# Attention of two 16-head layers: 64x64 score tiles, feature-major 32-column value tiles, and another memory for deferred heads

## The chip, the cores and the metric

The kernel runs as one program on the 8 cores of one Trainium2 chip. Each core takes 8 of the 64 sequences, 512 tokens, and the cores exchange nothing. A core has five engines with a queue each: PE (TensorE, matmuls), DVE (VectorE), ACT (ScalarE), POOL (GpSimd) and SP (SyncE, which here issues DMAs). They meet only through semaphores. The time is that of the slowest core, in microseconds on the device.

## The reference

`x` (64 sequences x 64 tokens x 256) goes through four cross-attention layers against a context of the same shape, and through two MLPs. Layers 0 and 1 are alike, 16 heads of 16 columns; the change is in these two and in where layer 3 keeps some heads. Layer 0:

```python
a = _layer_norm(audio_kv, ln_gamma, ln_beta)
Q = (hidden_states @ Wq.T).reshape(B, Tt, HEADS, HEAD_DIM).transpose(0, 2, 1, 3)
K = (a @ Wk.T).reshape(B, Ta, HEADS, HEAD_DIM).transpose(0, 2, 1, 3)
V = (a @ Wv.T).reshape(B, Ta, HEADS, HEAD_DIM).transpose(0, 2, 1, 3)
scores = jnp.einsum('bhtd,bhsd->bhts', Q, K) * scale
...
attn = jax.nn.softmax(scores, axis=-1)
out = jnp.einsum('bhts,bhsd->bhtd', attn, V)
out = out.transpose(0, 2, 1, 3).reshape(B, Tt, D)
out = out @ Wo.T
return hidden_states + jnp.tanh(gate) * out
```

Layer 1 normalises `x` first, has biases and no gate, and is followed by an MLP of 1024. Layer 2 attends over 256 channels, layer 3 has 16 heads of 128 columns, and an MLP of 1024 ends the kernel. All is float32.

## The kernel before

The 512 tokens of a core are 8 units (one sequence of 64 tokens) or 4 tiles of 128 tokens (two units); half s of a stage is two tiles. Activations and weights are split into a high and a low part, and each projection is three products (high by high, high by low, low by high), all recorded by one helper (L489). Names: `chain_hi`, `chain_lo` are the parts of the current layer's weights (ACT makes the high part, L1014, DVE the low one, L1328), `kv_hi`, `kv_lo` those of layer 3's key and value weights, `early_store` and `late_store` layer 3's finished keys and values, `c0T` and `cT` the context, `xT` the normalised x.

The stages follow each other: narrow (layers 0 and 1, about 20 to 112 us), mlp0, channel (layer 2), wide0 and wide1 (layer 3 in two halves of its tokens, to about 388), mlp1. Each engine's stream is written by hand. `narrow()` is a loop over 22 slots in each engine's code; layer 0 begins in slot 0 and layer 1 in slot 11, and a slot holds different steps of neighbouring units. A unit of a narrow layer goes

- PE scores: two 128x128 by 128x256 matmuls into one of two score banks (L605). The stationary `q_block` holds the 64 queries twice, in 64 rows each and zeros beside them, so that a score bank has two head halves on its partitions; two banks alternate between units.
- DVE adds the mask's bias (L1433) and takes the maximum (L1437); POOL subtracts it (L1787), ACT takes the exponential (L1102).
- PE turns the probabilities (L615, 4 transposes), ACT copies them out as `probsT` (L1108).
- PE attends (L635): 8 matmuls, one for each pair of heads, stationary 64 columns of `probsT`, moving 34 columns of `v_block`: 2 x 16 value columns and 2 columns of ones, whose product is the softmax's sum.
- For each tile DVE takes the reciprocal of 128x16 sums (L1445) and multiplies (L1447) into `x_norm`, token-major. For each half of a layer PE turns the result (L473), ACT and DVE split it into `headT_hi` (L1116) and `headT_lo` (L1456), PE projects it (L489), DVE adds to x (L1468, L1472), and the next normalisation begins (L1356 to L1371).

Between these steps stand pieces of layer 3's keys and values (`place_pieces`) and splits of weights (`place_splits`), each with its slot in a table. In wide1 the output products (L905) of heads 8 to 15 are left for the gaps behind heads 6, 7 and 8 (`LATE`), "first" or "last" in a gap, as pairs (head, half). Their parts wait in `kv_hi`, `kv_lo`, or for heads 14 and 15 in `cT_hi`, `cT_lo`; the last four key/value pieces (60 to 63) have to be used up before. Behind the last gap PE waits for x to be added to and normalised (L1631, L1371) and turns it (L473) for mlp1.

## Time and profile before

| | before |
|---|---|
| median of 3 runs | 422.8 us (422.02 to 423.32) |
| the profiled execution | 422.4 us |
| its span on the slowest core, core 0 | 420.6 us |
| spans of all cores | 416.7 to 420.6 us |
| mean granted clock of TensorE on core 0 | 0.984 of 2.4 GHz |
| PE busy | 390.3 us (93%), 3938 records |
| DVE, ACT, POOL busy | 247.2 (59%), 234.0 (56%), 138.9 us (33%) |

The span runs from the first to the last instruction of a core; the execution's time has 1.8 us around it. A float32 matmul of the attention leaves two records: 32 score matmuls are 64 records, 128 attend matmuls 256. Busy time of PE is the union of overlapping records, so busy divided by records is what one adds to the queue, and the mean of one record is longer.

### The profile page before, as it was taken

Reading aid. Unit: us, or ns where it says so; the run is one execution under the profiler, and the core shown is the slowest. Engines: PE = TensorE matmul, PEld = TensorE weight load, DVE = VectorE, ACT = ScalarE, POOL = GpSimd, SP = SyncE. Lnnn points to the kernel's source line nnn. Section 1 sums busy time; section 2 is a strip of 40 time slices with the busy share of each in tenths; the row PEclk is TensorE's granted clock in tenths of the full one; section 3 lists DMA queues with packets and bytes.
Section 4 is the critical chain, followed back from the end, with each engine's and each line's share of the span. In section 5 each row is a group of like instructions: output and inputs, shape, how many; then the busy total and the mean of one; then the engine's idle time right before and its main releaser. Section 6 shows DMA issues by size and latency. Waiting matters only on the chain.

```text
span 420.6 us, 9810 instructions; the slowest of 8 cores (416.7 to 420.6 us)
## 1 busy us (share of the span) xinstructions
PE 390.3 (93%) x3938; PEld 340.9 (81%) x3938; DVE 247.2 (59%) x533; ACT 234.0 (56%) x442; POOL 138.9 (33%) x183
## 2 busy tenths in 40 slices
PE   5598999998999999998999999999899999998797
PEld 4587898787899667587989989888679898887797
DVE  6677677594657455745624566348466453864742
ACT  2586744835686554648454554644474454654562
POOL 3284241752041400607640433425273410120300
PEclk9898999999999999999999999999999999999699
DMA  7748031140112310142403303322231011111001
GB/s 154 247 126 226 39 81 71 26 127 2 51 52 86 108 57 2 47 154 84 170 9 119 126 3 126 84 94 76 76 103 51 2 53 50 55 51 51 0 2 51
DMA packets 9997, 32.51 MB, mean 77 GB/s; under 512 B 1312, under 2 KB 3168, under 8 KB 9952
## 3 DMA queue, kind: packets, MB, share of 16 engines
q1 hardware_dynamic: 9952, 31.88, 24.4%
q8 instruction: 32, 0.52, 0.5%
q14 instruction: 13, 0.11, 0.1%
HBM read 30.31 MB, written 0.52 MB: 73 GB/s over the span
## 4 chain that ended last, share of the span: by engine, by line
PE 78%; DVE 8%; ACT 5%; issue 3%; DMA 3%; POOL 2%; SPq 1%; ACTq 0%; POOLq 0%; DVEq 0%
PE bank L489 39%; PE bank L905 9%; PE bank L738 5%; PE bank L858 4%; PE bank L635 3%; PE bank L885 3%; DMA x_norm<-in_xT 3%; PE bank L605 3%; PE bank L793 2%; PE bank L812 2%; PE bank L473 2%; PE bank L871 1%; PE bank L615 1%; DVE chain_lo L1328 1%; ACT chain_hi L1014 1%
## 5 line engine op out<-in xcount | busy, mean ns | idle before, releaser
L1809 POOL TENSOR_TENSOR probs_wide<-exp_wide,inv_sum 128x256 f32<-128x256 f32 x32 | 20.6, 646 | 96.4 <-DVE inv_sum L1615 96.4
L1328 DVE TENSOR_TENSOR chain_lo<-chain_raw,chain_hi 128x1024 fp32r<-128x1024 f32 x28 | 38.0, 1359 | 15.9 <-ACT chain_hi L1014 15.9
L1765 POOL TENSOR_TENSOR kv_lo<-kv_raw,kv_hi 128x256 fp32r<-128x256 f32 x44 | 36.6, 863 | 28.8 <-ACT kv_hi L1020 28.6
L489 PE MATMUL bank<-xT_hi,chain_hi 128*128 128x256 f32 (+1 forms) x148 | 40.7, 358 | 5.3 <-ACT q_wide L1220 1.9
L489 PE MATMUL bank<-xT_lo,chain_hi 128*128 128x256 f32 (+1 forms) x148 | 37.4, 335 | 0.5 <-DVE xT_lo L1385 0.2
L489 PE MATMUL bank<-xT_hi,chain_lo 128*128 128x256 f32 (+1 forms) x148 | 37.2, 334 | 0.0
L1220 ACT ACTIVATE q_wide<-bank,columns 128x512 f32<-128x512 f32 x32 | 22.0, 688 | 25.1 <-PE bank L489 23.6
L1603 DVE TENSOR_REDUCE row_max<-bank 128x4 f32<-128x260 f32 x32 | 13.3, 415 | 37.3 <-PE bank L858 37.3
L1742 POOL TENSOR_TENSOR rstd<-rstd,minus_half 128x2 f32<-128x2 f32 x14 | 10.2, 731 | 75.0 <-DVE rstd L1364 75.0
L1014 ACT ACTIVATE chain_hi<-chain_raw 128x1024 fp32r<-128x1024 f32 x28 | 29.4, 1049 | 7.1 <-DMA chain_raw<-in_chain 6.6
L489 PEld LDWEIGHTS bank<-xT_hi,chain_hi 128*128 128x128 f32 x148 | 24.1, 197 | 9.1 <-issue 7.8
L1226 ACT ACTIVATE exp_wide<-exp_wide 128x260 f32<-128x260 f32 x32 | 13.5, 422 | 32.0 <-DVE exp_wide L1606 31.7
L489 PE MATMUL bank<-kv_hi,cT_hi 128*128 128x256 f32 x128 | 27.2, 294 | 2.5 <-DVE late_store L1342 0.9
L489 PEld LDWEIGHTS bank<-xT_lo,chain_hi 128*128 128x128 f32 x148 | 25.6, 195 | 3.6 <-DVE xT_lo L1385 0.4
L489 PEld LDWEIGHTS bank<-xT_hi,chain_lo 128*128 128x128 f32 x148 | 25.8, 197 | 2.6
L1787 POOL TENSOR_TENSOR probs<-probs,row_max 128x512 f32<-128x512 f32 x16 | 17.7, 1107 | 28.0 <-DVE row_max L1437 28.0
L489 PE MATMUL bank<-kv_hi,cT_lo 128*128 128x256 f32 x128 | 25.7, 283 | 0.0
L489 PE MATMUL bank<-kv_lo,cT_hi 128*128 128x256 f32 x128 | 25.7, 282 | 0.0
L1622 DVE SCALAR_TENSOR_TENSOR head_lo<-bank,columns,head_hi 128x256 fp32r<-128x256 f32 x52 | 21.6, 477 | 6.2 <-ACT head_hi L1242 5.6
L489 PEld LDWEIGHTS bank<-kv_hi,cT_hi 128*128 128x128 f32 x128 | 20.2, 190 | 5.3 <-DVE late_store L1342 1.5
L489 PE MATMUL bank<-cT_hi,kv_hi 128*128 128x512 f32 x64 | 21.8, 421 | 0.0
L1165 ACT ACTIVATE hidden<-bank,columns 128x256 f32<-128x256 f32 x32 | 13.4, 469 | 14.2 <-PE bank L489 14.2
(198 smaller groups left out, 1042.6 us busy)
## 6 DMA issues: line engine op xcount, KB each, us to landing
chain_raw<-in_chain SPq DMA_DIRECT2D x28, 512.0 KB, 3.8
kv_raw<-in_kv SPq DMA_DIRECT2D x11, 768.0 KB, 4.7
contexts<-in_kv SPq DMA_DIRECT2D x5, 768.0 KB, 5.3
v_there<-v_here SPq DMA_DIRECT2D x8, 128.0 KB, 4.5
rows<-in_rows SPq DMA_DIRECT2D x1, 640.0 KB, 6.7
contexts<-in_ctx SPq DMA_DIRECT2D x2, 256.0 KB, 3.2
x_norm<-in_xT SPq DMA_DIRECT2D x1, 512.0 KB, 11.9
early_store<-in_ctxT SPq DMA_DIRECT2D x1, 512.0 KB, 13.8
```

What stands on the lines that cost most here:

```text
L489: mm = pe.matmul(to, stationary(left, k), moving(right, k), start=(n == 0 and k == 0), stop=(n == len(parts) - 1 and k == depth - 1))
L738: mm = pe.matmul(bank[:, first:first + D], left[:, at % HIDDEN_DEPTH, i * HALF + t * P:i * HALF + (t + 1) * P], right[:, (2 * j + i) % 4, ...
L858: mm = pe.matmul(score_banks[0][HALVES[t % 2], at:at + KEYS], q_wide[:, h % 2, t * P + j * SEQ:t * P + (j + 1) * SEQ], key_store(u)[:, h % ...
L905: mm = pe.matmul(wide_out_banks[s][:, u * D:(u + 1) * D], left[:, t * P:(t + 1) * P], right[:, h % 4, :], start=(h == 0 and u == 0 and k = ...
L1014: nc.scalar.activation(chain_hi[:, b % CHAIN_SLOTS, :], chain_raw[:, b % CHAIN_RAW, :], ACT.Identity).then_inc(chain_high, 1)
L1220: nc.scalar.activation(q_wide[:, h % 2, :], front[0][:, :], ACT.Identity, bias=col(f"bq_w{i}", h)).then_inc(front_read[0], 1)
L1226: nc.scalar.activation(here, here, ACT.Exp, scale=WIDE_SCALE).then_inc(w_exped, 1)
L1328: nc.vector.tensor_tensor(chain_lo[:, at, :], chain_raw[:, b % CHAIN_RAW, :], chain_hi[:, at, :].bitcast(F32), ALU.subtract).then_inc(chai ...
L1622: last = nc.vector.scalar_tensor_tensor(out=of_sequence(low, j), in0=bank.rearrange("p (t n) -> p t n", n=SEQ), scalar=col(f"bias_v_w{i}", ...
L1765: last = nc.gpsimd.tensor_tensor(kv_lo[:, at, part], raw_of(u)[:, part], kv_hi[:, at, part].bitcast(F32), ALU.subtract)
L1787: nc.gpsimd.tensor_tensor(probs[:, at, :, :], probs[:, at, :, :], top, ALU.subtract).then_inc(shifted, 1)
L1809: nc.gpsimd.tensor_tensor(probs_wide[:, h % 2, :, :], exp_wide[:, h % 2, :, 0:SEQ], inv, ALU.mult).then_inc(w_normed, 1)
```

## The change

Both narrow layers are tiled anew, and three neighbouring things are moved.

- Scores go by tile, not by unit: 8 matmuls with a stationary 64 rows x 64 queries of `qT` and 256 moving columns of `k_block`. Row halves go to the two banks, the tile's two units to partition halves. Queries are read into a plain `qT` (2 ACT instructions of 128x256 for a half in place of 4 of 64x256), and nothing has to be zeroed. A score waits until both units of the tile before are read (`biased` of 2n), since a tile fills both banks.
- Attends go by tile: 32 matmuls, stationary 128x32 (a pair's values, or `ones_pair`, ones for each head of a pair), moving 64 columns of `probsT`. 16 give the value sums feature-major, 16 give the softmax's sums, each repeated on the 16 rows of its head. The reciprocal is 128x256, the product is written to `heads`, feature-major, and PE's turn of the heads is gone. `headT_hi`, `headT_lo` are split from `heads`; projecting waits for a new semaphore, `heads_low`.
- POOL sets `ones_pair` in three steps ahead of its first shift; its zeroing of `q_block` goes, DVE's setting of ones in `v_block` too; mask work shrinks from 512 to 256 columns.
- The low parts of weights get slots of their own (`LOW`), layer 1's first key projection goes from slot 3 to 5, its copies and the placing of swapped values move by a slot or two.
- Layer 3's deferred heads 10 to 15 wait in `spare_heads`, over the memory of layer 2, which is done by then. `LATE` and the last four key/value pieces of wide1 are placed anew.

```diff
-PAIR_COLUMNS = 2 * NHD + 2
+PAIR_COLUMNS = 2 * NHD
...
-LATE[6, "first"], LATE[6, "last"] = [(8, 0)], [(8, 1)]
-LATE[7, "first"], LATE[7, "last"] = [(9, 0), (9, 1), (10, 0), (10, 1), (11, 0), (11, 1)], [(12, 0), (13, 0)]
-LATE[8, "first"], LATE[8, "last"] = [(12, 1), (13, 1)], [(14, 0), (15, 0), (14, 1), (15, 1)]
+LATE[6, "first"], LATE[6, "last"] = [(8, 0)], [(9, 0)]
+LATE[7, "first"], LATE[7, "last"] = [(8, 1), (9, 1), (10, 0)], [(11, 0), (12, 0), (13, 0)]
+LATE[8, "first"], LATE[8, "last"] = [(10, 1), (11, 1)], [(14, 0), (15, 0), (12, 1), (13, 1), (14, 1), (15, 1)]
...
-place_pieces(48, "wide1", ["turn", "turn", "late", "last", 2, 3, 5, 6, 8, 9, 11, 12, 13, 14, 15, 17])
+place_pieces(48, "wide1", ["turn", "turn", "late", "last", 2, 3, 5, 6, 8, 9, 11, 12, 15, 17, 21, 22])
...
-place_splits("chain", 2, "narrow", [2, 3, 7, 14, 21])
+place_splits("chain", 2, "narrow", [2, 4, 7, 13, 20], [4, 5, 9, 18, 21])
...
-            if spare_at >= 2 * KV_SLOTS:
-                return cT_hi[:, spare_at - 2 * KV_SLOTS, :], cT_lo[:, spare_at - 2 * KV_SLOTS, :]
-            part = slice(spare_at % 2 * TOK, (spare_at % 2 + 1) * TOK)
-            return kv_hi[:, spare_at // 2, part], kv_lo[:, spare_at // 2, part]
+            if spare_at >= 6:
+                return cT_hi[:, spare_at - 6, :], cT_lo[:, spare_at - 6, :]
+            return spare_heads[:, 2 * spare_at, :], spare_heads[:, 2 * spare_at + 1, :]
...
-            def narrow_score(g, b):
-                n, s = UNITS * g + b, b // 4
-                if b % 4 == 0:
+            def narrow_score(g, t):
+
+                n, s = TILES * g + t, t // HALF_TILES
+                if t % HALF_TILES == 0:
                     pe.wait_ge(*((first_queries_read[s], 1) if g == 0 else (front_read[s], front_use(s, "q1") + 1)))
                     if g == 0 or s == 0:
                         pe.wait_ge(front_read[s], front_use(s, f"k{g}") + 1)
-                if n > UNITS:
+                if n >= TILES:
                     pe.wait_ge(last_keys_read, KT)
-                wait_count(pe, biased, n - 1)
+                wait_count(pe, biased, 2 * n)
                 for m in range(KT):
-                    mm = pe.matmul(score_banks[n % 2][:, m * HALF:(m + 1) * HALF],
-                                   q_block[:, m, b, :, :].rearrange("p h n -> p (h n)"),
-                                   k_block[:, m, b, :, :].rearrange("p h n -> p (h n)"), start=True, stop=True)
+                    for bank, rows_of in zip(score_banks, HALVES):
+                        for half, part in enumerate(HALVES):
+                            b = 2 * t + half
+                            mm = pe.matmul(bank[part, m * HALF:(m + 1) * HALF], qT[rows_of, m, b * SEQ:(b + 1) * SEQ],
+                                           k_block[rows_of, m, b, :, :].rearrange("p h n -> p (h n)"), start=True, stop=True)
                 mm.then_inc(scored, 1)
...
-            def narrow_attend(g, b):
-
-                n, tile = UNITS * g + b, TILES * g + b // 2
-                pe.wait_ge(turned_read, n + 1)
-                if b % 4 == 0:
-                    s = b // 4
-                    pe.wait_ge(ones_set, 2)
+            def narrow_attend(g, t):
+
+                tile = TILES * g + t
+                pe.wait_ge(turned_read, 2 * (tile + 1))
+                if t % HALF_TILES == 0:
+                    s = t // HALF_TILES
+                    pe.wait_ge(ones_set, 3)
                     pe.wait_ge(v_placed, 2 * g + s + 1)
                     pe.wait_ge(front_read[s], front_use(s, f"v{g}") + 1)
-                if n < 4:
-                    pe.wait_ge(first_queries_read[n // 2], 1)
+                if tile < 2:
+                    pe.wait_ge(first_queries_read[tile], 1)
                 wait_count(pe, head_normal, tile - 1)
-                for m in range(KT):
+                for total in range(2):
                     for half in range(2):
-                        for j in range(2):
-                            pair = m * QH + half * 2 + j
-                            mm = pe.matmul(head_banks[tile % 2][HALVES[b % 2], pair * PAIR_COLUMNS:(pair + 1) * PAIR_COLUMNS],
-                                           probsT[:, b % 2, m * 2 + j, half * SEQ:(half + 1) * SEQ], v_block[:, b, pair, :],
-                                           start=True, stop=True)
+                        for m in range(KT):
+                            first = total * HALF + m * P + half * SEQ
+                            for j in range(QH):
+                                pair = m * QH + j
+                                mm = pe.matmul(head_banks[tile % 2][j * PAIR_COLUMNS:(j + 1) * PAIR_COLUMNS, first:first + SEQ],
+                                               ones_pair[:, :] if total else v_block[:, 2 * t + half, pair, :],
+                                               probsT[:, (2 * t + j // 2) % NARROW_DEPTH, m * 2 + j % 2, half * SEQ:(half + 1) * SEQ],
+                                               start=True, stop=True)
                 mm.then_inc(attended, 1)
-
-            def narrow_turn_heads(g, s):
-                pe.wait_ge(head_normal, TILES * g + HALF_TILES * (s + 1))
-                wait_count(pe, front_read[s], front_use(s, f"heads{g}"))
-                transpose_half(front[s], s, x_norm).then_inc(front_full[s], 1)
 
             def narrow_project(g, s):
                 b, hi, lo = chain_weights(f"L{g}", "vo")
-
+                pe.wait_ge(heads_low, 2 * g + s + 1)
...
                 for m in range(KT):
-                    for half, part in enumerate(HALVES):
-                        last = nc.scalar.activation(q_block[part, m, units, half, :],
-                                                    bank[part, m * HALF:(m + 1) * HALF].rearrange("p (b n) -> p b n", n=SEQ),
-                                                    ACT.Identity, bias=col("bq1", m)[part] if g else 0.0)
+                    last = nc.scalar.activation(qT[:, m, part], bank[:, m * HALF:(m + 1) * HALF], ACT.Identity,
+                                                bias=col("bq1", m) if g else 0.0)
...
             def narrow_head_normal(g, t):
 
-                tile = TILES * g + t
-                heads = head_banks[tile % 2][:, 0:PAIRS * PAIR_COLUMNS].rearrange("p (h n) -> p h n", n=PAIR_COLUMNS)
-                inv = inv_heads[:, tile % 2, :].rearrange("p (h j) -> p h j", j=2)
-                dve.wait_ge(attended, UNITS * g + 2 * (t + 1))
-                nc.vector.reciprocal(inv, heads[:, :, 2 * NHD:]).then_inc(head_inverted, 1)
+                tile, bank = TILES * g + t, head_banks[(TILES * g + t) % 2]
+                dve.wait_ge(attended, tile + 1)
+                wait_count(dve, head_normal, tile)
+                nc.vector.reciprocal(inv_heads[:, :], bank[:, HALF:]).then_inc(head_inverted, 1)
                 dve.wait_ge(head_inverted, tile + 1)
-                nc.vector.tensor_tensor(x_norm[:, t, :].rearrange("p (h j n) -> p h j n", j=2, n=NHD),
-                                        heads[:, :, 0:2 * NHD].rearrange("p h (j n) -> p h j n", j=2),
-                                        inv.rearrange("p h (j a) -> p h j a", a=1).broadcast_to([P, PAIRS, 2, NHD]),
-                                        ALU.mult).then_inc(head_normal, 1)
+                nc.vector.tensor_tensor(heads[:, :, t * P:(t + 1) * P], bank[:, 0:HALF].rearrange("p (m n) -> p m n", m=KT),
+                                        inv_heads[:, :].rearrange("p (m n) -> p m n", m=KT), ALU.mult).then_inc(head_normal, 1)
 
             def narrow_heads_low(g, s):
                 dve.wait_ge(heads_high, 2 * g + s + 1)
                 part = slice(s * HALF, (s + 1) * HALF)
-                for m in range(KT):
-                    last = nc.vector.scalar_tensor_tensor(out=headT_lo[:, m, part], in0=front[s][:, m * HALF:(m + 1) * HALF],
-                                                          scalar=col("bv1", m) if g else 0.0,
-                                                          in1=headT_hi[:, m, part].bitcast(F32), op0=ALU.add, op1=ALU.subtract)
-                last.then_inc(front_read[s], 1)
+                if g:
+                    for m in range(KT):
+                        last = nc.vector.scalar_tensor_tensor(out=headT_lo[:, m, part], in0=heads[:, m, part], scalar=col("bv1", m),
+                                                              in1=headT_hi[:, m, part].bitcast(F32), op0=ALU.add, op1=ALU.subtract)
+                else:
+                    last = nc.vector.tensor_tensor(headT_lo[:, :, part], heads[:, :, part], headT_hi[:, :, part].bitcast(F32),
+                                                   ALU.subtract)
+                last.then_inc(heads_low, 1)
...
+            pool.wait_ge(given_low, 4)
+            nc.gpsimd.memset(ones_pair[:, :], 0.0).then_inc(ones_set, 1)
+            for j, part in enumerate(HALVES):
+                pool.wait_ge(ones_set, 1 + j)
+                nc.gpsimd.memset(ones_pair[part, j * NHD:(j + 1) * NHD], 1.0).then_inc(ones_set, 1)
+            pool.wait_ge(ones_set, 3)
```

Three places of the order. The first is PE in layer 1, before: score of a unit, turn and attend of earlier ones.

```order
L605 MATMUL bank<-k_block,q_block 128x256 [waits narrow_biased,last_keys_read]
L605 MATMUL bank<-k_block,q_block 128x256
L615 MATMUL bank<-ident,probs 128x128 [waits narrow_turned_read,narrow_exped]
L615 MATMUL bank<-ident,probs 128x128 x3
L635 MATMUL bank<-v_block,probsT 64x34 [waits front_read0,v_placed,narrow_head_normal,ones_set,narrow_turned_read]
L635 MATMUL bank<-v_block,probsT 64x34 x7
L605 MATMUL bank<-k_block,q_block 128x256 [waits narrow_biased,last_keys_read,front_read1]
L605 MATMUL bank<-k_block,q_block 128x256
```

The same place now, where each score row stands for a tile:

```order
L624 MATMUL bank<-ident,probs 128x128 [waits narrow_turned_read,narrow_exped]
L624 MATMUL bank<-ident,probs 128x128 x3
L615 MATMUL bank<-k_block,qT 64x256 [waits narrow_biased,last_keys_read,front_read1]
L615 MATMUL bank<-k_block,qT 64x256 x7
L646 MATMUL bank<-probsT,v_block 32x64 [waits front_read0,v_placed,narrow_head_normal,ones_set,narrow_turned_read]
L646 MATMUL bank<-probsT,v_block 32x64 x15
L646 MATMUL bank<-probsT,ones_pair 32x64 x16
```

Scores stand at every second slot, eight matmuls for two; attends stand at every second slot too, 32 for 16.

The second is DVE between layer 0's first and second half (slots 8 to 10), before:

```order
L1371 TENSOR_SCALAR x_norm<-x,mean_var,rstd 128x256
L1445 RECIPROCAL inv_heads<-bank 128x16 [waits narrow_attended]
L1447 TENSOR_TENSOR x_norm<-bank,inv_heads 128x256 [waits narrow_head_inverted]
L1342 TENSOR_TENSOR early_store<-bank,kv_shift 128x512 [waits kv_shifted,kv_full]
L1408 TENSOR_SCALAR k_block<-bank,columns,bk_block 128x4x64 [waits bk_ready,last_keys_full]
L1408 TENSOR_SCALAR k_block<-bank,columns,bk_block 128x4x64 x3
L1385 TENSOR_TENSOR xT_lo<-xT,xT_hi 128x2x256 [waits turn_high]
L1445 RECIPROCAL inv_heads<-bank 128x16 [waits narrow_attended]
L1447 TENSOR_TENSOR x_norm<-bank,inv_heads 128x256 [waits narrow_head_inverted]
L1342 TENSOR_TENSOR early_store<-bank,kv_shift 128x512 [waits kv_shifted,kv_full]
L1408 TENSOR_SCALAR k_block<-bank,columns,bk_block 128x4x64 [waits bk_ready,last_keys_full]
L1408 TENSOR_SCALAR k_block<-bank,columns,bk_block 128x4x64 x3
```

The same place now:

```order
L1446 RECIPROCAL inv_heads<-bank 128x256 [waits narrow_head_normal,narrow_attended]
L1448 TENSOR_TENSOR heads<-bank,inv_heads 128x2x128 [waits narrow_head_inverted]
L1344 TENSOR_TENSOR early_store<-bank,kv_shift 128x512 [waits kv_shifted,kv_full]
L1410 TENSOR_SCALAR k_block<-bank,columns,bk_block 128x4x64 [waits bk_ready,last_keys_full]
L1410 TENSOR_SCALAR k_block<-bank,columns,bk_block 128x4x64 x3
L1330 TENSOR_TENSOR chain_lo<-chain_raw,chain_hi 128x1024 [waits chain_high]
L1387 TENSOR_TENSOR xT_lo<-xT,xT_hi 128x2x256 [waits turn_high]
L1446 RECIPROCAL inv_heads<-bank 128x256 [waits narrow_head_normal,narrow_attended]
L1448 TENSOR_TENSOR heads<-bank,inv_heads 128x2x128 [waits narrow_head_inverted]
L1344 TENSOR_TENSOR early_store<-bank,kv_shift 128x512 [waits kv_shifted,kv_full]
L1410 TENSOR_SCALAR k_block<-bank,columns,bk_block 128x4x64 [waits bk_ready,last_keys_full]
L1410 TENSOR_SCALAR k_block<-bank,columns,bk_block 128x4x64 x3
```

The reciprocals have 16 times the elements, and one `chain_lo` has come in between.

The third is PE at the end of wide1, before; bank1 gathers the first half of the tokens, bank3 the second:

```order
L905 MATMUL bank1<-chain_hi,cT_hi 128x256 x2
L905 MATMUL bank1<-chain_lo,cT_hi 128x256 x2
L905 MATMUL bank1<-chain_hi,cT_lo 128x256 x2
L905 MATMUL bank3<-chain_hi,cT_hi 128x256 x2
L905 MATMUL bank3<-chain_lo,cT_hi 128x256 x2
L905 MATMUL bank3<-chain_hi,cT_lo 128x256 x2
L905 MATMUL bank3<-chain_hi,cT_hi 128x256 x2
L905 MATMUL bank3<-chain_lo,cT_hi 128x256 x2
L905 MATMUL bank3<-chain_hi,cT_lo 128x256 x2
L473 MATMUL bank0<-ident,x_norm 128x128 x4
```

The same place now:

```order
L908 MATMUL bank1<-chain_lo,spare_heads 128x256 x2
L908 MATMUL bank1<-chain_hi,spare_heads 128x256 x2
L908 MATMUL bank3<-chain_hi,spare_heads 128x256 x2
L908 MATMUL bank3<-chain_lo,spare_heads 128x256 x2
L908 MATMUL bank3<-chain_hi,spare_heads 128x256 x4
L908 MATMUL bank3<-chain_lo,spare_heads 128x256 x2
L908 MATMUL bank3<-chain_hi,spare_heads 128x256 x4
L908 MATMUL bank3<-chain_lo,spare_heads 128x256 x2
L908 MATMUL bank3<-chain_hi,spare_heads 128x256 x4
L908 MATMUL bank3<-chain_lo,spare_heads 128x256 x2
L908 MATMUL bank3<-chain_hi,spare_heads 128x256 x2
L479 MATMUL bank0<-ident,x_norm 128x128 x4
```

Four products of the second half (24 matmuls) stand behind the last of the first half, where two stood (12 matmuls).

## Rows read from the trace of the kernel before

**Rows 1.** The page's chain that ended last, shares of the span by engine

```profile
PE 78%; DVE 8%; ACT 5%; issue 3%; DMA 3%; POOL 2%; SPq 1%; ACTq 0%; POOLq 0%; DVEq 0%
```

**Rows 2.** Windows of core 0: length, busy PE, PEld, DVE, ACT, POOL, clock, DMA, GB/s

```profile
20.00:110.00 90.00, 84.26 (x686) 74.09 (x686) 62.19 (x122) 56.93 (x108) 39.86 (x42) 0.98 0.29 82
67.08:99.41 32.33, 30.82 (x249) 26.69 (x249) 21.86 (x41) 19.53 (x35) 16.72 (x17) 1.00 0.17 50
32.00:34.00 2.00, 1.09 (x16) 1.01 (x16) 1.97 (x2) 1.94 (x6) 1.47 (x3) 1.00 0.43 49
35.00:38.00 3.00, 3.00 (x14) 2.78 (x14) 1.97 (x3) 0.55 (x1) 1.95 (x1) 0.55 1.00 261
391.00:396.00 5.00, 3.57 (x17) 3.60 (x18) 2.73 (x9) 1.93 (x5) 0.93 (x2) 0.50 0.00 0
```

**Rows 3.** PE's groups of instructions, by form: busy us, mean ns of one

```profile
L605 PE MATMUL bank<-k_block,q_block 128*128 128x256 f32 x64 | 18.3, 411 | 1.8 <-ACT q_block L1063 1.8
L635 PE MATMUL bank<-v_block,probsT 128*64 128x34 f32 x256 | 17.9, 225 | 0.7 <-issue 0.7
L858 PE MATMUL bank<-early_store,q_wide 128*64 128x65 f32 x288 | 13.1, 229 | 0.0
L885 PE MATMUL bank<-probsT_wide,early_store 64*64 64x64 f32 x576 | 10.5, 221 | 0.5 <-ACT probsT_wide L1233 0.5
L473 PE MATMUL bank<-ident,x_norm 128*128 128x128 f32 x56 | 9.0, 283 | 4.9 <-DVE x_norm L1371 3.5 <-DVE x_norm L1447 0.8 <-ACT v_block L1096 0.6
```

**Rows 4.** DVE's groups of instructions, by form

```profile
L1445 DVE RECIPROCAL inv_heads<-bank 128x16 f32<-128x16 f32 x8 | 2.0, 254 | 5.4 <-PE bank L635 5.3
L1615 DVE RECIPROCAL inv_sum<-row_sum 128x4 f32<-128x4 f32 x32 | 5.7, 178 | 1.1
L1562 DVE RECIPROCAL inv_sum<-row_sum 128x2 f32<-128x2 f32 x8 | 1.2, 155 | 0.0
L1447 DVE TENSOR_TENSOR x_norm<-bank,inv_heads 128x256 f32<-128x256 f32 x8 | 3.4, 425 | 0.3
L1433 DVE SCALAR_TENSOR_TENSOR probs<-bank,mask_bias 128x512 f32<-128x512 f32 x16 | 11.0, 687 | 5.0 <-PE bank L605 5.0
L1437 DVE TENSOR_REDUCE row_max<-probs 128x8 f32<-128x512 f32 x16 | 11.0, 686 | 0.5
```

**Rows 5.** DVE in order of time, narrow: start, us, line, operation, idle before

```profile
56.05 1.56 DVE L1371 TENSOR_SCALAR x_norm<-x,mean_var,rstd 128x256 f32<-128x256 f32 x2 [0.82 <-POOL rstd L1742]
...
59.31 1.89 DVE L1408 TENSOR_SCALAR k_block<-bank,columns,bk_block 128x256 f32<-128x256 f32 x4
...
78.07 0.68 DVE L1385 TENSOR_TENSOR xT_lo<-xT,xT_hi 128x512 fp32r<-128x512 f32 x1
...
86.97 1.36 DVE L1422 COPY v_block<-v_there 64x256 f32<-64x256 f32 x2
...
99.61 0.69 DVE L1472 TENSOR_TENSOR x<-bank,x 128x512 f32<-128x512 f32 x1 [1.77 <-PE bank L489]
...
102.45 0.74 DVE L1371 TENSOR_SCALAR x_norm<-x,mean_var,rstd 128x256 f32<-128x256 f32 x2 [0.82 <-POOL rstd L1742]
```

**Rows 6.** PE in order of time, narrow

```profile
67.08 1.13 PE L605 MATMUL bank<-k_block,q_block 128*128 128x256 f32 x4 [0.18 <-ACT q_block L1063]
...
97.89 0.50 PE L489 MATMUL bank<-chain_hi,headT_hi 128*128 128x256 f32 x2 [0.35 <-DVE headT_lo L1456]
...
110.74 0.40 PE L489 MATMUL bank<-chain_hi,headT_hi 128*128 128x256 f32 x2
```

**Rows 7.** PE, then DVE, in order of time, end of wide1

```profile
386.03 0.40 PE L905 MATMUL bank<-chain_hi,cT_hi 128*128 128x256 f32 x2
...
389.86 0.75 PE L473 MATMUL bank<-ident,x_norm 128*128 128x128 f32 x4 [2.25 <-DVE x_norm L1371]
...
386.23 0.69 DVE L1631 TENSOR_TENSOR x<-bank,x 128x512 f32<-128x512 f32 x1 [0.59 <-PE bank L905]
...
389.72 1.22 DVE L1328 TENSOR_TENSOR chain_lo<-chain_raw,chain_hi 128x1024 fp32r<-128x1024 f32 x1
```

131 lines of the change are left out of this document (67 added, 64 removed).

## The prediction

> **What bounds the kernel now.** I read the chain of waits first, then the windows of the narrow stage, the groups of PE and DVE there, and last the order of time at the places where the streams meet. The chain is PE for 78% and DVE for 8% [rows 1]: the kernel is bound by matmuls, so an edit that takes work from PE pays, as long as nothing takes PE's place. In the narrow stage, 20 to 110 us, PE is busy 84.3 of 90 us and DVE 62.2 [rows 2]. PE idles 5.7 us in all; DVE has 28 us to spare over the stage, but not at every point of it.
>
> **What PE gains.** Scores are 18.3 us in 64 records, 0.286 us each; attends 17.9 us in 256 records, 0.070 us each [rows 3]. The new scores are 8 tiles of 8 matmuls, 128 records of the same 256 moving columns. Layer 3's 64x64 matmuls (576 records, 10.5 us, 0.018 us each for 64 columns) show four such tiles at once [rows 3]: by that a score record costs a quarter of 0.286, 128 of them 9.2 us; one after the other they cost 36.6 us. I take 9.2. The new attends are 512 records of 64 columns: at 0.018 us, as four abreast, 9.3 us; at 0.045 us, as the 128x64 matmuls of layer 3 that go two abreast (288 records, 13.1 us) [rows 3], 23 us. Four column groups of 32 fit side by side, so I take 10. The turn of the heads is 16 of 56 records at 0.161 us (9.0 us over 56) [rows 3], 2.6 us. PE thus loses some 9 + 8 + 2.6 = 20 of its 84 us.
>
> **What DVE pays.** Eight reciprocals of 128x16 at 0.254 us become eight of 128x256. No row has one of that size, so I bound it. From below: an elementwise operation over 256 columns takes 0.425 us (L1447). From above: the rows of 2, 4 and 16 columns took 0.155, 0.178 and 0.254 us [rows 4]; 2 to 4 gives 11.5 ns a column, 4 to 16 gives 6.3, 2 to 16 gives 7.1. For 256 columns that is 3.0, 1.8 or 1.95 us. I take R = 1.9 us, between the two that reach to the nearest row, 16 columns. So DVE gets 8 x 1.65 = 13 us more, about 75 of 90 us, and it stands above PE's 64: the bound of the stage changes hands. Whether that is a gain is decided where DVE's stream is a string of work with PE waiting behind it, and there are three such stretches. The multiplication behind it (0.43 us) stays; one reciprocal and its product are R + 0.43.
>
> The Trainium skill, "VectorE: DVE Perf Modes", section "First, the fixed hardware budget", says that a reciprocal runs as an iterative divide with a repeat count of 8. With the 0.96 GHz that its section "Specifications" gives for VectorE, that makes 8.3 ns a column and some 2.25 us, an estimate; six of them in series would put 2.1 us on the sum below. The slopes of rows 4 agree that a column is dear, at 6.3 to 11.5 ns.
>
> **First stretch: from layer 0's normalisation to layer 1's first score.** Before, it runs from 56.05 [rows 5] to 67.08, 11.0 us, and ends on ACT's read of the queries [rows 6]. Now the score needs all of layer 1's key copies on DVE (L1408), and ahead of these stand, in the order shown: normalising 1.56, reciprocal and product, a 128x512 addition, four key copies 1.89, a weight split 1.22 [rows 7] that has moved in, the low part of x 0.68, a second reciprocal and product, an addition, four key copies 1.89 [rows 5]. Additions of 128x512 count 0.69, as the others of that shape. Together 1.56 + 3.78 + 1.22 + 0.68 + 1.38 + 0.86 + 2R = 9.5 + 2R = 13.3 us: +2.3 us. PE's shorter attends can't help, since they stand before and beside this.
>
> **Second: from that score to the end of layer 1's first projection.** Before, 67.08 to 99.4, as the 12 matmuls of a projection from 97.89 [rows 6] take 1.6 us (386.03 to 389.86 less 2.25 is such a dozen) [rows 7]. That is 32.3 us in which PE worked 30.8 and DVE 21.9 [rows 2]: the stretch that PE bounds. Now the low part of x's second half is ready at the old pace, 78.75 - 67.08 = 11.7 us [rows 5], then a projection 1.6, the read of the queries (two of 128x256, 0.8 by L1447's size), a tile's scores (16 records) 1.1: 15.2. From there DVE is the string: four times bias and maximum at 0.687 + 0.686 [rows 4], 5.5; two reciprocals with products, 2R + 0.86; an addition 0.69; placing values 1.36 [rows 5]; low part of the heads 0.85; with R = 1.9 13.1 us. Then the projection, 1.6. Sum 29.9: -2.4 us. Scores in a single buffer cost nothing here, since the next tile's run beside a reciprocal.
>
> **Third: from there to the second projection.** Before 99.4 to 110.74, 11.3 us. Now: x is added from 99.61 and normalised until 103.2 [rows 5], 3.7 us after 99.4; two reciprocals with products, an addition, two low parts (0.69 and 0.85): 6.8 + 2R = 10.6: -0.7 us. The turns of the heads, which PE had to do in between, are gone; x's turn for the MLP lies beside the reciprocals.
>
> **Ahead of 56 us** I count nothing. Gains are half of PE's 17 us and faster reads of queries. Against them: two reciprocals, scores that wait for both units of the tile before, and POOL's three settings of ones ahead of its first shift, for which 0 to 1 us is my allowance. I bound it by 3 us either way: 3 of PE's 8 us could come through, or two more reciprocals' 3.3 could stand in the path.
>
> **End of wide1.** Four half products stand behind the first half's last where two stood, as the order shows; two more are 12 matmuls, 1.6 us. x's first half is thus added 1.6 us sooner than at 386.23, and PE's gap of 2.25 us ahead of turning it shrinks to 0.7 [rows 7]: -1.6 us, while the products themselves are as many as before. The key/value pieces at later steps (15 to 22) are the same matmuls at other places; with nothing in wide1 waiting for them I count nothing, and up to 1 us lost if a head waits for its stored keys. New mask, query and zeroing work lies before 20 us beside DMAs.
>
> **Sum.** +2.3 - 2.4 - 0.7 - 1.6 = -2.4 us. The profiled execution took 422.4 us, 1.8 over its span, and so 420.0; the median of the runs is 0.4 higher, and I put that on top: **420.4 us**. Six reciprocals lie in series, so 0.1 us of R is 0.6 us of the sum. What a measurement can tell from no change is 0.3%: faster is below 421.5, slower above 424.1.
>
> **Rivals.**
> A cheap reciprocal: if it costs like other operations of 256 columns, 0.45 us, the six in series give back 6 x 1.45 = 8.7 us, and the time is about 412. For it: nothing in rows 4 but that L1447 has that price. Against it: the slope over three sizes.
>
> A dear reciprocal: at 3.0 us, the slope of 11.5 ns, the six add 6.6 and the time is 427; half-way, at 2.45 us, they add 3.3, 423.7. It decides from 2.1 us on, where the gain falls under 0.3%. For it: the step from 2 to 4 columns. Against it: the nearer pair, 4 to 16, gives 6.3. By the Trainium skill's repeat count, as estimated above, the time would be 422.5, no change.
>
> Slower by the clock: PE will idle some 25 us instead of 5.7, in gaps of one to four us while DVE works. Rows 2 show what a gap can do: from 32 to 34 us PE worked 1.09 of 2 us, and from 35 to 38 the granted clock was 0.55, near the lower of its levels, 1.2 GHz, though PE was busy all 3 us; at the end, after the gap of 2.25 us, it was 0.50 over 5 us. A fall thus costs PE 1.5 to 2 us where PE is what is waited for. One fall is covered by DVE's surplus; from two more on in the stretches above, it decides: three or four falls give 5 to 7 us, 425 to 427. For it: the gap ahead of layer 1's first score, some 4 us. Against it: DVE sets the pace in the first stretch and the third, so that a slow PE is half hidden. The Trainium skill, "TensorE: Matmul & The Clock Gate", section "HAM oscillation", describes the same: a matmul kernel that waits in every step starts each step cold; the rows agree for the two gaps.
>
> Tiles that don't run side by side: scores 36.6 and attends 23 us in place of 36.2 together make PE 23 us longer, and PE is the bound again: about 443. For it: no row has a 64x64 tile with 256 moving columns or a 32-column tile. Against it: layer 3's two kinds do run side by side.
>
> No change: the narrow stage's sum is within 1 us of nothing by itself, and if PE waits for POOL or ACT at the end of wide1 the 1.6 us don't come: 421.5 to 424.
>
> **Chances.** Forecast 0.45 (own range 418.8 to 422.0; 0.42 of it under 421.5, 0.03 above). Cheap reciprocal 0.10, faster. Dear reciprocal 0.13, 0.05 of it within 0.3%, 0.08 slower. Clock 0.17, 0.03 of it within, 0.14 slower. Tiles in series 0.05, slower. No change 0.10. Faster 0.52, same 0.21, slower 0.27. For 8 in 10 the range runs from 414.5, which takes in up to 3 us saved ahead of 56 us and half of a cheap reciprocal, to 426.5, all but the dearest reciprocal and tiles in series.
>
> **What would show it.** R in the groups of DVE: near 1.9 us. Score records' busy time near 9 us and attends' near 10. First score of layer 1 some 13 us after the normalisation's start, with DVE's key copies ahead of it and no longer ACT. PE's busy share of the narrow stage near 0.7, DVE's above 0.8. The gap ahead of PE's turn at the end of wide1 near 0.7 us. The prediction is wrong if R is under 1.2 us, if the granted clock of the narrow stage falls below 0.9, or if PE still is busy over 80 us there.

## The result, and the profile after

The changed kernel takes 418.27 us, median of 7 runs (417.16 to 420.21), against 422.8 us for the kernel before (421.41 to 423.46, 7 runs): ratio 0.9903, 95% interval 0.9885 to 0.9921, by the ratio some 4.1 us less. The profiled execution took 418.03 us over a span of 416.2 us. First the page of that execution, busy time and chain of waits; the chain answers to [rows 1]:

```profile
PE 376.2 (90%) x4242; PEld 324.0 (78%) x4242; DVE 257.4 (62%) x529; ACT 229.3 (55%) x432; POOL 137.0 (33%) x185
...
PE 65%; DVE 15%; issue 7%; ACT 6%; POOL 3%; DMA 2%; SPq 0%; POOLq 0%; ACTq 0%; DVEq 0%
```

PE's share of the chain has fallen from 78 to 65%, DVE's has risen from 8 to 15%. The windows of core 4, the slowest (length, then busy PE, PEld, DVE, ACT, POOL, granted clock, DMA share, GB/s), answer to the first of [rows 2]:

```profile
20.00:110.00 90.00, 71.69 (x984) 59.22 (x983) 72.65 (x117) 52.75 (x99) 38.15 (x44) 0.94 0.27 81
26.00:29.00 3.00, 3.00 (x16) 2.77 (x15) 0.00 (x0) 2.98 (x6) 3.00 (x5) 0.58 0.40 139
93.00:97.00 4.00, 4.00 (x61) 3.83 (x50) 2.05 (x2) 2.74 (x4) 0.64 (x1) 0.57 0.18 57
```

In the narrow stage DVE now is as busy as PE, and the granted clock falls near 26 and 93 us, where no core of the kernel before lost it. The groups of instructions that are new, by form (busy us, mean ns of one, idle before), answer to [rows 3, 4]:

```profile
L615 PE MATMUL bank<-k_block,qT 64*64 64x256 f32 x128 | 9.2, 402 | 3.3 <-DVE probs L1435 1.2 <-ACT qT L1064 1.1 <-DVE k_block L1399 0.9
L646 PE MATMUL bank<-probsT,v_block 128*32 128x64 f32 x256 | 5.2, 222 | 5.2 <-ACT probsT L1108 3.9 <-issue 1.3
L646 PE MATMUL bank<-probsT,ones_pair 128*32 128x64 f32 x256 | 5.2, 221 | 0.0
L1446 DVE RECIPROCAL inv_heads<-bank 128x256 f32<-128x256 f32 x8 | 14.0, 1749 | 0.0
```

Scores fell from 18.3 to 9.2 us, attends from 17.9 to 10.4; the reciprocals rose from 2.0 to 14.0.

The first turn of probabilities comes at different times on the 8 cores (24.8 to 26.3 us in this kernel, 25.3 to 28.9 before), so one core's times of day say little. The table below has the lengths of stretches in us, each row from one execution, as means over the 8 cores, read from each core's order of time: "start" is the first turn of probabilities; "L0" from there to layer 1's normalisation; "first" from there to layer 1's first score; "second" to the first matmul of layer 1's first projection; "third" to that of the second; "middle" to the end of the last deferred head; "gap" to PE's turn of x for the last MLP; "rest" to the last instruction. All twelve kernels of the experiments are in it. The last three rows are single cores on which the granted clock held at its full level from the first turn to the second projection.

| | start | L0 | first | second | third | middle | gap | rest | sum |
|---|---|---|---|---|---|---|---|---|---|
| before | 26.8 | 27.3 | 11.0 | 30.8 | 13.0 | 276.9 | 2.24 | 30.6 | 418.6 |
| after | 25.5 | 26.1 | 12.9 | 29.2 | 12.5 | 277.6 | 0.84 | 30.4 | 415.0 |
| old_slots | 25.2 | 29.0 | 12.2 | 30.8 | 12.3 | 277.6 | 0.83 | 30.4 | 418.3 |
| all_old_slots | 25.2 | 30.7 | 13.0 | 32.5 | 12.1 | 277.5 | 0.83 | 30.3 | 422.1 |
| before_slots | 27.7 | 30.7 | 11.0 | 31.5 | 12.9 | 276.9 | 2.24 | 30.3 | 423.3 |
| before_key5 | 26.8 | 25.8 | 11.0 | 31.5 | 12.8 | 276.9 | 2.24 | 31.8 | 419.0 |
| before_mask | 26.1 | 28.0 | 11.0 | 30.8 | 13.0 | 276.9 | 2.24 | 30.6 | 418.8 |
| recip16 | 25.1 | 25.3 | 9.6 | 26.0 | 11.0 | 277.5 | 0.83 | 30.6 | 405.9 |
| att2_L0 | 25.2 | 28.0 | 13.3 | 28.9 | 12.9 | 277.6 | 0.83 | 30.4 | 417.1 |
| att2_L1 | 25.1 | 26.2 | 13.0 | 30.6 | 12.8 | 277.5 | 0.84 | 30.3 | 416.3 |
| late_undo | 25.3 | 25.7 | 13.2 | 28.7 | 12.7 | 276.7 | 2.25 | 30.7 | 415.2 |
| low7 | 25.3 | 26.0 | 12.6 | 28.8 | 12.4 | 277.6 | 0.83 | 30.5 | 413.9 |
| low7_act_piece | 25.3 | 25.7 | 12.2 | 32.0 | 12.2 | 277.6 | 0.83 | 30.5 | 416.4 |
| joined | 25.4 | 25.7 | 12.6 | 28.4 | 12.1 | 277.3 | 0.83 | 30.3 | 412.6 |
| before, core 2 | 25.6 | 26.7 | 11.0 | 30.8 | 12.8 | 276.9 | 2.25 | 30.9 | 417.0 |
| after, core 6 | 26.2 | 25.3 | 12.6 | 28.4 | 12.1 | 277.6 | 0.83 | 30.3 | 413.3 |
| recip16, core 0 | 25.0 | 24.8 | 9.7 | 26.0 | 11.0 | 277.5 | 0.84 | 31.2 | 406.1 |

From before to after: start -1.3, L0 -1.2, first +1.9, second -1.6, third -0.5, middle +0.7, gap -1.4, rest -0.2: -3.6 us on the mean of the cores. The spans' maximum fell by more, 4.4 (420.6 to 416.2), as the cores now lie closer together. In before_key5 the rest of 31.8 us comes from cores 0 to 3, whose granted clock in that execution was 0.80 to 0.81 from 400 us on; it says nothing of the edit.

Part of these differences is the clock. On cores that kept it, a stretch of the narrow layers has the same length within 0.05 us from core to core: 12.61 to 12.64 us for the first stretch on five cores of the changed kernel, 13.24 to 13.54 on the three that lost the clock there. From the core of the kernel before that kept it to the one of the changed kernel, L0 is 1.4 us shorter, the first stretch 1.6 longer, the second 2.4 and the third 0.8 shorter. From L0 to the third stretch the clock thus costs the changed kernel 2.4 us on the mean of the cores (80.7 against 78.3 on core 6), and cost the kernel before 0.8.

DVE in the first stretch of the changed kernel, in order of time (start, us, line, operation, idle before), answers to [rows 5]:

```profile
51.78 1.56 DVE L1373 TENSOR_SCALAR x_norm<-x,mean_var,rstd 128x256 f32<-128x256 f32 x2 [0.81 <-POOL rstd L1743]
53.27 1.74 DVE L1446 RECIPROCAL inv_heads<-bank 128x256 f32<-128x256 f32 x1
...
57.79 1.22 DVE L1330 TENSOR_TENSOR chain_lo<-chain_raw,chain_hi 128x1024 fp32r<-128x1024 f32 x1
...
59.53 1.75 DVE L1446 RECIPROCAL inv_heads<-bank 128x256 f32<-128x256 f32 x1
...
62.25 1.89 DVE L1410 TENSOR_SCALAR k_block<-bank,columns,bk_block 128x256 f32<-128x256 f32 x4
```

No row after the first has an idle time in brackets: DVE works without a break to 64.1 us, and the score follows at 65.2. (The rows overlap a little: their sum is 12.9 us, the string lasts 12.4.) PE in the three stretches and at the end answers to [rows 6, 7]:

```profile
62.48 1.05 PE L495 MATMUL bank<-cT_hi,kv_hi 128*128 128x512 f32 x2 [1.60 <-DVE early_store L1344]
...
65.17 1.50 PE L615 MATMUL bank<-k_block,qT 64*64 64x256 f32 x16
...
92.50 0.65 PE L646 MATMUL bank<-probsT,v_block 128*32 128x64 f32 x32 [2.98 <-ACT probsT L1108]
...
94.40 0.78 PE L495 MATMUL bank<-chain_hi,headT_hi 128*128 128x256 f32 x2
...
385.88 0.66 PE L479 MATMUL bank<-ident,x_norm 128*128 128x128 f32 x4 [0.83 <-DVE x_norm L1373]
```

PE waits 2.98 us for ACT ahead of layer 1's third attend; behind that wait a pair of projection matmuls takes 0.78 us where it took 0.50. The last line is the gap of 2.25 us at the end of wide1, now 0.83. Core 6 kept the clock behind the same wait for ACT:

```profile
90.96 0.65 PE L646 MATMUL bank<-probsT,v_block 128*32 128x64 f32 x32 [2.99 <-ACT probsT L1108]
...
92.43 0.50 PE L495 MATMUL bank<-chain_hi,headT_hi 128*128 128x256 f32 x2
```

### The profile page after: what moved, and what is told of

Same layout as the page of the kernel before. It is cut to its first block, busy times and chain, and to the rows that moved or that the text cites. A ratio compares the mean times of both kernels' runs of the same rounds, so it can differ in the third digit from the quotient of the medians.

```text
span 416.2 us, 10398 instructions; the slowest of 8 cores (413.3 to 416.2 us)
## 1 busy us (share of the span) xinstructions
PE 376.2 (90%) x4242; PEld 324.0 (78%) x4242; DVE 257.4 (62%) x529; ACT 229.3 (55%) x432; POOL 137.0 (33%) x185
## 3 DMA queue, kind: packets, MB, share of 16 engines
q1 hardware_dynamic: 9952, 31.85, 25.8%
## 4 chain that ended last, share of the span: by engine, by line
PE 65%; DVE 15%; issue 7%; ACT 6%; POOL 3%; DMA 2%; SPq 0%; POOLq 0%; ACTq 0%; DVEq 0%
PE bank L495 33%; PE bank L908 8%; PE bank L741 6%; PE bank L861 4%; PE bank L888 3%; DVE inv_heads L1446 2%; PE bank L796 2%; PE bank L815 2%; DMA columns<-in_columns 2%; PE bank L874 1%; DVE x_norm L1373 1%; POOL rstd L1743 1%; POOL probs L1788 1%; ACT chain_hi L1017 1%; DVE probs L1435 1%
## 5 line engine op out<-in xcount | busy, mean ns | idle before, releaser
L1766 POOL TENSOR_TENSOR kv_lo<-kv_raw,kv_hi 128x256 fp32r<-128x256 f32 x44 | 36.5, 861 | 28.7 <-ACT kv_hi L1023 28.7
L1330 DVE TENSOR_TENSOR chain_lo<-chain_raw,chain_hi 128x1024 fp32r<-128x1024 f32 x28 | 36.8, 1316 | 13.8 <-ACT chain_hi L1017 13.7
L495 PE MATMUL bank<-xT_hi,chain_hi 128*128 128x256 f32 (+1 forms) x148 | 39.7, 350 | 4.3 <-ACT q_wide L1222 2.5
L1607 DVE TENSOR_REDUCE row_max<-bank 128x4 f32<-128x260 f32 x32 | 13.2, 414 | 37.5 <-PE bank L861 37.5
L1222 ACT ACTIVATE q_wide<-bank,columns 128x512 f32<-128x512 f32 x32 | 22.0, 687 | 25.6 <-PE bank L495 24.2
L495 PE MATMUL bank<-kv_hi,cT_hi 128*128 128x256 f32 x128 | 27.3, 295 | 5.1 <-DVE early_store L1344 1.9
L1228 ACT ACTIVATE exp_wide<-exp_wide 128x260 f32<-128x260 f32 x32 | 13.5, 421 | 32.0 <-DVE exp_wide L1610 31.7
L495 PEld LDWEIGHTS bank<-xT_lo,chain_hi 128*128 128x128 f32 x148 | 25.1, 191 | 4.7 <-DVE xT_lo L1387 1.9
L1788 POOL TENSOR_TENSOR probs<-probs,row_max 128x512 f32<-128x512 f32 x16 | 18.3, 1149 | 31.0 <-DVE row_max L1439 30.9
L495 PEld LDWEIGHTS bank<-xT_hi,chain_lo 128*128 128x128 f32 x148 | 25.1, 191 | 2.6
L495 PE MATMUL bank<-kv_hi,cT_lo 128*128 128x256 f32 x128 | 25.7, 283 | 0.0
L495 PE MATMUL bank<-kv_lo,cT_hi 128*128 128x256 f32 x128 | 25.7, 282 | 0.0
L1034 ACT ACTIVATE early_store<-bank,columns 128x512 f32<-128x512 f32 x18 | 12.3, 685 | 18.0 <-PE bank L495 18.0
```

The lines of the kernel that those rows point to most:

```text
L495: mm = pe.matmul(to, stationary(left, k), moving(right, k), start=(n == 0 and k == 0), stop=(n == len(parts) - 1 and k == depth - 1))
L1222: nc.scalar.activation(q_wide[:, h % 2, :], front[0][:, :], ACT.Identity, bias=col(f"bq_w{i}", h)).then_inc(front_read[0], 1)
L1330: nc.vector.tensor_tensor(chain_lo[:, at, :], chain_raw[:, b % CHAIN_RAW, :], chain_hi[:, at, :].bitcast(F32), ALU.subtract).then_inc(chai ...
L1766: last = nc.gpsimd.tensor_tensor(kv_lo[:, at, part], raw_of(u)[:, part], kv_hi[:, at, part].bitcast(F32), ALU.subtract)
L1788: nc.gpsimd.tensor_tensor(probs[:, at, :, :], probs[:, at, :, :], top, ALU.subtract).then_inc(shifted, 1)
```

## The experiments

The main question was whether DVE's reciprocals stand on the path or beside PE's work; then where the 3.6 us come from, since the trace puts gains in stretches in which I had counted nothing. Each ratio is to the kernel before as measured beside that run (its medians lie from 422.07 to 424.01 us), so runs are set against each other by their ratios. The edits are shown in part; "..." stands for what is left out.

**recip16**: a reciprocal of 16 columns in place of 256, spread over all of them. It leaves out the sums of the other 240 columns.

```diff
-nc.vector.reciprocal(inv_heads[:, :], bank[:, HALF:]).then_inc(head_inverted, 1)
+nc.vector.reciprocal(inv_heads[:, 0:16], bank[:, HALF:HALF + 16]).then_inc(head_inverted, 1)
...
```

> The changed kernel with the reciprocal taken of 16 columns and spread over the 256 (it divides by the wrong head's sums). One reciprocal falls from 1.75 to about 0.25 us. Theory: six of the eight stand in series with the end of the narrow layers, so 6 x 1.5 = 9 us at most, and about 6 us once PE's own work bounds the stretch from layer 1's first score on: 410 to 413 us. Rival: PE still bounds the narrow layers and DVE's longer reciprocals lie beside it: under 2 us, 416.5 or more.

Measured 409.15 us, ratio to before 0.9660 (0.9643 to 0.9678): by the ratios some 10 us less than the changed kernel, by the means of the table 9. Its reciprocals, by form:

```profile
L1446 DVE RECIPROCAL inv_heads<-bank 128x16 f32<-128x16 f32 x8 | 2.0, 251 | 1.4 <-PE bank L646 1.3
```

1.5 us less on each. On the mean the first and the second stretch lose 3.3 and 3.2 us, the third 1.5, and L0 0.8. Part of that is the clock, as the cores that kept it show (core 6 of the changed kernel, core 0 of this one): there the first stretch loses 3.0 us, the full price of two reciprocals, the second 2.4, the third 1.1, L0 0.4, 6.9 in all. The other 2 us of the mean are falls of the clock that went away: between the first turn and the second projection seven cores of the changed kernel have one, and two of this one. So the theory holds, reciprocals in series of which PE's own work hides some (about 6 us); the time went below its 410 to 413 by the clock. The rival (under 2 us) falls.

**att2_L0** and **att2_L1**: every attend of one layer twice, 4.5 us more of PE. The edit for layer 0 (layer 1 has `g == 1`):

```diff
+                for again in range(2 if g == 0 else 1):
-                for total in range(2):
+                    for total in range(2):
```

> The changed kernel with each attend of layer 0 done twice (the same products again): 4 x 1.13 = 4.5 us more of PE, 3.4 us of it ahead of layer 0's first projection. Theory: the stretch ahead of layer 1's normalisation became shorter since PE was its bound before, and PE now has some slack there (five waits of 0.3 to 1.3 us), so about half of the 3.4 us shows: +1 to +2 us. Rival A: PE still bounds it: +3.4 us. Rival B: it is paced by POOL, ACT and DVE, and the gain came from an earlier start alone: under 0.5 us.

> The changed kernel with each attend of layer 1 done twice: 4.5 us more of PE. Theory: DVE is the string from the third tile on, and only the third tile's attends, right ahead of the turn and the first projection, show: +0.5 to +1 us, less if the busier PE keeps the clock up there. Rival: PE bounds layer 1: +3.4 to +4.5 us.

Layer 0 doubled: 421.36 us, ratio 0.9957 (0.9932 to 0.9981), about 2.3 us more than the changed kernel by the ratios. The table has +1.9 in L0 and +0.4 in the first stretch. That is the theory's answer, a little above its upper end; on cores that kept the clock L0 goes from 25.3 to 27.4 us, so 2.2 of the 3.4 us show, and PE paces more than half of L0. Layer 1 doubled: 419.74 us, 0.9927 (0.9902 to 0.9951), about 1 us more; 1.4 in the second stretch, 0.3 in the third. That is the theory's number, but only in part its reason. No core loses the clock ahead of the first projection now, where six cores of the changed kernel did; against cores that kept it there, the second stretch is longer by 2.0 us or more (30.3 to 30.9 for 28.4) and the third by 0.8 (12.84 for 12.06). So 2.8 of the 4.5 us show, more than the one attend ahead of the projection, and the clock gives some of it back. Both rivals (all shows, nothing shows) fall.

**late_undo**: order of deferred heads and last pieces of wide1 as before.

```diff
...
-LATE[8, "first"], LATE[8, "last"] = [(10, 1), (11, 1)], [(14, 0), (15, 0), (12, 1), (13, 1), (14, 1), (15, 1)]
+LATE[8, "first"], LATE[8, "last"] = [(12, 1), (13, 1)], [(14, 0), (15, 0), (14, 1), (15, 1)]
...
-place_pieces(48, "wide1", ["turn", "turn", "late", "last", 2, 3, 5, 6, 8, 9, 11, 12, 15, 17, 21, 22])
+place_pieces(48, "wide1", ["turn", "turn", "late", "last", 2, 3, 5, 6, 8, 9, 11, 12, 13, 14, 15, 17])
```

> The changed kernel with the order of deferred heads (LATE) and the last four key/value pieces of wide1 put back as they were before; the heads stay in channel memory. Theory: PE's gap ahead of turning x for the last MLP goes back from 0.83 to about 2.25 us (+1.4 us), and the 0.7 us that wide1 got longer by comes back, so the kernel takes about 0.7 us more than the changed one, 419.0 us. Rival: wide1's 0.7 us is not from the moved pieces; then +1.4 to 1.6 us, 419.8. Second rival: the gap is filled by something else and nothing changes.

Measured 418.65 us, ratio 0.9895 (0.9872 to 0.9918): not to be told from the changed kernel by its time. The trace can tell: PE's gap is back (core 7),

```profile
387.06 0.66 PE L479 MATMUL bank<-ident,x_norm 128*128 128x128 f32 x4 [2.25 <-DVE x_norm L1373]
```

and the middle is 0.9 us shorter. So in the trace the late heads win 1.4 us and pay 0.9 of it back in wide1: 0.5 us net. That fits the theory's 0.7, less well its rival's 1.4 to 1.6; the times by themselves show neither.

**old_slots**: the slots of the weight splits and of the key projection undone, new tiles and late heads kept; DVE's fold and placing of values stay in their new slots.

```diff
-place_splits("chain", 2, "narrow", [2, 4, 7, 13, 20], [4, 5, 9, 18, 21])
+place_splits("chain", 2, "narrow", [2, 3, 7, 14, 21])
...
-                    elif slot == 5:
+                    elif slot == 3:
                         narrow_key(1, 0)
...
```

> The changed kernel with layer 1's first key projection back in slot 3, its copies in slots 4 to 6 and all weight splits of the narrow stage in the slots of before (high and low part in the same slot: 2, 3, 7, 14, 21). The low part that the changed kernel makes in the stretch ahead of layer 1's first score (1.2 us there) then stands two slots earlier. Theory: PE waits for the weights of that projection again, as it did for 0.9 us, up to 1 us more ahead of layer 0's first projection, but 1.2 us less from layer 1's normalisation to its first score: 418 to 418.5 us, no change as a sum, with these two opposite differences in the trace. Rival: the slots are most of the shorter stretch in layer 0, and the kernel is 1.5 us or more slower.

Measured 422.31 us, ratio to before 1.0003 (0.9989 to 1.0017): the whole gain is gone. The rival, the slots, is right. L0 is 2.9 us longer than in the changed kernel, and the second stretch 1.6 us; the first is 0.7 shorter, for the 1.2 expected. PE, then DVE, on core 7:

```profile
27.83 0.66 PE L624 MATMUL bank<-ident,probs 128*128 128x128 f32 x4
31.52 0.48 PE L495 MATMUL bank<-cT_hi,chain_hi 128*128 128x256 f32 x2 [3.03 <-issue]
...
31.25 0.16 DVE L1551 TENSOR_TENSOR out_bias<-bank,columns 128x1 f32<-128x1 f32 x1
```

PE stands 3.0 us before layer 1's first key projection, though nothing in layer 0 needs it yet, and the scores are queued behind it. The profile names no releaser, but the end of the wait falls on DVE's last read of the fold's bank (31.25 + 0.16 = 31.41), for which the projection waits in the code (`front_read[0]`), and which this kernel had left in the new slot 3. So the experiment mixed two orders, and all_old_slots undoes the rest.

**all_old_slots**: old_slots, and DVE's fold and placing of values in their old slots too.

```diff
-                    if slot == 3:
+                    if slot == 2:
                         channel_fold()
...
-                    if slot in (3, 5):
-                        place_swapped_values(0, slot // 4)
+                    if slot in (2, 5):
+                        place_swapped_values(0, slot // 3)
...
```

> As old_slots, and DVE's folding of layer 2's weights and its placing of swapped values back in slots 2, 5, 12 and 15 as well. In old_slots PE's first key projection of layer 1 waited 3.0 us until 31.5, just when DVE had folded (it ends at 31.4; the fold's bank is the projection's), and the fold had been left in its later slot there. Theory now: that wait was made by the half-undone slots, so with all slots old it shrinks to 1 us or so, L0 is some 27 us in place of 29.0, the second stretch stays at 30.8 (its weight split is back), and the kernel takes about 420.3 us, ratio 0.994 to 0.996: the tiles and the late heads are then worth some 2 us, the slots some 2. Rival: the projection waits as long in any case (for its weights), L0 stays near 29 us and the kernel at 422, no gain without the slots.

Measured 425.47 us, median of 10, ratio to before 1.0039 (1.0023 to 1.0055): tiles and late heads in the old order are slower than the kernel before, by 0.4%. My theory (0.994 to 0.996) falls, its rival holds and more than holds. (The table's 422.1 against 418.6 is a larger difference; its row of the kernel before is of another round, and beside this run that kernel took 424.01 us.) PE, then DVE, in L0, and DVE, then PE, in the second stretch, on core 5:

```profile
31.80 0.79 PE L495 MATMUL bank<-cT_hi,chain_hi 128*128 128x256 f32 x2 [3.65 <-DVE chain_lo L1330]
...
34.66 1.99 PE L615 MATMUL bank<-k_block,qT 64*64 64x256 f32 x16
...
29.64 2.10 DVE L1330 TENSOR_TENSOR chain_lo<-chain_raw,chain_hi 128x1024 fp32r<-128x1024 f32 x1
...
85.56 1.60 DVE L1330 TENSOR_TENSOR chain_lo<-chain_raw,chain_hi 128x1024 fp32r<-128x1024 f32 x1 [2.80 <-ACT chain_hi L1017]
...
93.63 1.99 PE L615 MATMUL bank<-k_block,qT 64*64 64x256 f32 x16 [4.05 <-DVE probs L1435]
```

With the fold early, the projection waits 3.65 us for the low part of its own weights, and the scores behind it take 1.99 us for 1.09, at the lower clock. In the second stretch DVE waits 2.80 us for ACT to make the high part of a split, and PE then 4.05 us for DVE. Against the changed kernel L0 is 4.5 us longer and the second stretch 3.3. So the moved slots, all together, are worth 1.0039 less 0.9903, some 1.4% or 5.7 us, to the kernel with the new tiles. Which of them is worth what the next two runs tell for the old tiles alone.

**before_slots**: the slot moves alone, in the kernel before.

```diff
-place_splits("chain", 2, "narrow", [2, 3, 7, 14, 21])
+place_splits("chain", 2, "narrow", [2, 4, 7, 13, 20], [4, 5, 9, 18, 21])
...
-                        place_swapped_values(0, slot // 3)
+                        place_swapped_values(0, slot // 4)
...
```

> The kernel before with the slot moves alone: layer 1's first key projection in slot 5, its copies in 5 and 6, the weight splits' high and low parts and the placing of swapped values in the slots of the changed kernel; tiles, reciprocals and late heads as before. Theory: the projection no longer stands in the queue ahead of scores while its weights are not ready (0.9 us of waiting and a fall of the clock before), but PE has little to gain elsewhere, since it is busy 28.6 of 31 us up to layer 1's normalisation: 1 to 1.5 us less there, nothing in layer 1's stretches, 421 us. Rival A: the slots alone are worth the 3.6 us that the changed kernel loses without them: 418.5. Rival B: nothing, since a PE that is the bound takes the same work in either order: 422.

Measured 428.29 us, ratio 1.0140 (1.0106 to 1.0174): 5.7 us slower, which neither the theory nor its rivals had. L0 is 3.4 us longer. PE on core 1:

```profile
33.01 0.60 PE L617 MATMUL bank<-ident,probs 128*128 128x128 f32 x4
36.75 1.80 PE L637 MATMUL bank<-v_block,probsT 128*64 128x34 f32 x16 [3.14 <-ACT probsT L1110]
...
35.11 1.43 DVE L1424 COPY v_block<-v_there 64x256 f32<-64x256 f32 x2
```

The old order attends to a unit one slot after its turn, three slots after its score; the values are now placed in slot 3, and PE stands 3.1 us ahead of the attend. The profile puts the wait down to ACT, whose copy for this unit had ended at 31.01; DVE placed the values until 36.54, 0.2 us before the attend. The new attends begin a slot later. That fold and placing are the cause, and not the key projection, the next run was to tell.

**before_key5**: as before_slots, but DVE's fold and placing of values left in their old slots (2, 5, 12, 15); key projection and splits in the new ones.

```diff
-                    elif slot == 3:
+                    elif slot == 5:
                         narrow_key(1, 0)
...
```

> As before_slots, but with DVE's folding and placing in their old slots (2, 5, 12, 15), so that only the key projection, its copies and the weight splits move in the kernel before. Theory: the loss of before_slots came from values placed in slot 3 for an attend in slot 3; without that the kernel is within 1 us of before, 421.5 to 423.5, since PE bounds L0 and takes the same work in either order. Rival A: the later weight splits are the loss, and it stays near 428. Rival B: the key projection's move wins 1 us or more by itself: under 421.5.

Measured 423.02 us, median of 10, ratio 0.9974 (0.9957 to 0.9991). The loss is gone, so it came from the fold's and the placing's slots; the rival that it stays falls. By the ratio 1.1 us are won, 0.4 to 1.8, on the line between the theory (within 1 us) and its rival B (1 us or more), so the times leave both open. The trace has L0 at 25.8 us on every core, where the kernel before has 26.7 on five and 28.3 on the three that lost the clock there; the second stretch is 0.7 longer. So the projection's move wins 0.9 us in L0 and keeps the clock, and something in the second stretch, where the splits moved, takes 0.7 back. PE on core 0, at the place of the projection:

```profile
33.18 1.09 PE L637 MATMUL bank<-v_block,probsT 128*64 128x34 f32 x16 [0.77 <-issue]
34.20 1.13 PE L607 MATMUL bank<-k_block,q_block 128*128 128x256 f32 x4
```

The projection no longer stands between attend and scores. So the change without its slots loses 0.4%, the new slots of projection and splits alone win 0.3%, and the whole change, with the fold's and the placing's slots too, wins 1.0%.

**before_mask**: the mask laid out for all partitions by the host, as the changed kernel has it too, in the kernel before.

```diff
-sp.dma_start(mask_bytes[:, :], a["mask"].broadcast_to([P, TOK])).then_inc(mask_loaded, 16)
+sp.dma_start(mask_bytes[:, :], a["mask"]).then_inc(mask_loaded, 16)
...
```

> The kernel before with the mask laid out for all 128 partitions ahead of time, so that its load reads 512 contiguous bytes a partition in place of one row that is broadcast; nothing else changes. In the changed kernel the first half of x landed on the mean of the cores at 11.4 us in place of 12.8, and the first turn of probabilities began 1.3 us earlier. Theory: the load of the mask, which stands just ahead of x's in the queue, made x's land late, so this edit alone lands x about 1.4 us earlier and takes 1.0 to 1.4 us off, 421.8 us. Rival: x's landing is set by the amount of data ahead of it, or by zeroing that went away, and nothing changes here.

Measured 421.94 us, ratio 0.9999 (0.9981 to 1.0016). ACT's first use of x, on core 0, which came at 15.17 in the profile before:

```profile
10.87 0.62 ACT L1037 ACTIVATE xT_hi<-x_norm 128x512 fp32r<-128x512 f32 x1
```

On the mean of the cores it comes at 11.3 us instead of 12.8, so that half of the theory holds. The other half falls: the start is 0.6 us earlier, L0 0.7 longer, and nothing is left of it at the end. L0 is longer by the clock: seven cores lost it there (28.1 to 28.3 us) and one kept it (26.7), against three and five in the kernel before. Whether the earlier start made it fall on more cores, or it fell so in this execution, is not shown.

**low7**: the weight split that had moved into the first stretch, two slots earlier.

```diff
-place_splits("chain", 2, "narrow", [2, 4, 7, 13, 20], [4, 5, 9, 18, 21])
+place_splits("chain", 2, "narrow", [2, 4, 7, 13, 20], [4, 5, 7, 18, 21])
```

> The changed kernel with one weight split's low part on DVE, and the load that follows it, moved from slot 9 to slot 7, from the string of work between layer 1's normalisation and its first score into DVE's wait of 3 us for layer 0's first projection. Theory: that string is DVE's alone, so the first score comes 1.15 us sooner and the kernel takes 417.1 us. Rival: PE or ACT ends that stretch as soon as DVE does less, and under 0.4 us is won.

Measured 417.79 us, ratio 0.9904 (0.9881 to 0.9927): the same as the changed kernel. The split does lie in DVE's wait now, but DVE and PE on core 0 show other waits:

```profile
59.27 1.76 DVE L1446 RECIPROCAL inv_heads<-bank 128x256 f32<-128x256 f32 x1 [0.43 <-PE bank L646]
...
62.23 0.70 PE L495 MATMUL bank<-cT_hi,kv_hi 128*128 128x512 f32 x2 [1.40 <-DVE early_store L1344]
...
64.15 1.09 PE L615 MATMUL bank<-k_block,qT 64*64 64x256 f32 x16 [0.30 <-DVE k_block L1410]
```

The reciprocal waits 0.43 us for PE's attends. The stretch is 12.0 us on five cores (12.6 before the edit) and 13.5 on three, where the clock fell. Where the clock held 0.6 of the 1.15 us is won and the rest is PE's pace, so the rival has half of it.

**low7_act_piece**: as low7; PE's piece of slot 19 stands ahead of the third attend, and ACT copies out turned probabilities ahead of the heads' high part.

```diff
-                    if slot not in (L1_START, 19, NARROW_SLOTS - 1):
+                    if slot not in (L1_START, NARROW_SLOTS - 1):
                         fill("narrow", slot, pieces=slice(0, 1))
...
```

> As low7, and two orders more: ACT copies out the turned probabilities ahead of the heads' high part in slots 7 and 18, and PE's key/value piece of slot 19 stands ahead of layer 1's third attend in place of behind its first projection. In the changed kernel PE waited 3.0 us ahead of that attend and then took 2.56 us for a projection that takes 1.6 at the full clock. Theory: with the gap filled the clock holds and the projection costs 1.6 us, 1.0 us less, and layer 0's first projection comes 0.4 us sooner: 415.7 us. Rival: the clock falls all the same, since PE still waits, or DVE then waits for the piece: no more than low7 wins.

Measured 419.48 us, ratio 0.9941 (0.9922 to 0.9960): slower than low7 by 1.6 us. The first projection's place on core 0:

```profile
92.29 1.22 PE L495 MATMUL bank<-cT_hi,kv_hi 128*128 128x512 f32 x2 [3.59 <-ACT early_store L1034]
...
96.61 0.49 PE L495 MATMUL bank<-chain_hi,headT_hi 128*128 128x256 f32 x2
```

The piece waits for ACT to empty its bank (`early_store`), and ACT has that behind the heads' high part: the wait of 3 us became one of 3.6, and the clock falls behind it (a pair of 512 columns in 1.22 us for 0.73), so the second stretch is 32.0 us. The rival is right, for a reason that it named only in part.

**joined**: the same with ACT's emptying of the bank ahead of the heads' high part in slot 18, and the old steps for wide1's pieces.

```diff
...
+                            if g:
+                                fill("narrow", slot)
                             narrow_heads_high(g, 0)
...
```

> The changed kernel with four moves: the low part of one weight split in slot 7 (as low7); in slots 7 and 18 ACT copies out turned probabilities and, in slot 18, layer 3's keys ahead of the heads' high part; PE's key/value piece of slot 19 ahead of layer 1's third attend; and wide1's last four pieces at their old steps (13, 14, 15, 17) with the new order of late heads. Theory: the piece no longer waits for ACT behind the heads' high part (3.6 us when it did), so the clock holds and layer 1's first projection comes at most 28.4 us after the first score on all cores, 0.8 us less on the mean; wide1 gets 0.9 us shorter while the gap at its end stays at 0.83 us; with low7's 0.3 us, 416.3 us. Rival for the piece: PE's extra 1.4 us stands ahead of the projection and shows in full, 1.4 us more. Rival for wide1: the longer way comes from the order of late heads, and the pieces change nothing.

Measured 415.43 us, median of 6 (414.55 to 416.39), ratio 0.9826 (0.9799 to 0.9852): faster than both kernels, its interval clear of the changed kernel's. PE on core 6, and the clock of that place:

```profile
90.94 0.73 PE L495 MATMUL bank<-cT_hi,kv_hi 128*128 128x512 f32 x2 [1.27 <-ACT early_store L1034]
...
94.14 0.51 PE L495 MATMUL bank<-chain_hi,headT_hi 128*128 128x256 f32 x2
...
89.00:97.00 8.00, 5.55 (x91) 4.30 (x90) 7.26 (x10) 5.32 (x10) 1.22 (x1) 1.00 0.10 35
```

The gap is 1.27 us, the clock holds at 1.00, and the second stretch is 28.4 us on all 8 cores (28.4 to 29.6 in the changed kernel). The third is 12.05 on all. Both are the lengths that core 6 of the changed kernel has, so the piece fills the gap and adds nothing to the path, and what is won there is the clock. The middle is only 0.3 us shorter: the rival for wide1 has most of it, and by subtraction the order of late heads costs the other 0.6 us that late_undo got back.

## Why the prediction was right or wrong, by its own steps

Predicted 420.4 us, in a range of 414.5 to 426.5, faster at 0.52; measured 418.27. It is faster, and by more than the likeliest case's own range (418.8 to 422.0). That the total came so near is in part luck: the four terms that I counted came to -1.6 us for -2.4, and what I had put at nothing, -2.5 ahead of 56 us and +0.7 in the middle, made it -3.6 on the mean of the cores.

- **What PE gains**: scores 9.2 us, as forecast; attends 10.4 for 10; the turns of heads gone. The prices are right, and the rival of tiles that don't run side by side is out. But PE's share of the narrow stage is 0.80 (71.7 of 90 us), not near 0.7, and over the whole kernel PE is busy 14 us less (390.3 to 376.2), not 20. The lower clock lengthens some of what is left (the turns of probabilities take 11.0 us for 9.8); where the rest went is open.
- **What DVE pays**: R = 1.75 us for 1.9. The lower slope of [rows 4], 6.3 ns a column, was the right one: 1749 less 251 over 240 columns is 6.2. The cheap and the dear reciprocal are both out, and recip16 shows what the cheap one would have been worth: 409.15 us, for the 412 of that rival. The Trainium skill's repeat count of 8 ("VectorE: DVE Perf Modes", "First, the fixed hardware budget") gave an estimate of 2.25 us, 8.3 ns a column; the trace has 1.75 us, and the measurement decides.
- **First stretch**: +1.9 for +2.3, for the reason given: no break in DVE's string. With R at 1.75 the sum gives +2.0. That this meets the mean is chance: where the clock held it is +1.6, since the rows of the string overlap by some 0.5 us, and three cores that lost the clock make up the difference.
- **Second**: -1.6 for -2.4. The missing part is the clock: PE's wait of 3 us ahead of the third attend was not in my list, and on six cores the attend, the turn and the projection behind it ran at the lower clock (0.57 over 4 us on core 4). Cores 1 and 6, which kept the clock behind the same wait, have 28.4 us, -2.4. joined, where that wait is filled, has it on all cores.
- **Third**: -0.5 for -0.7, and -0.8 where the clock held.
- **Ahead of 56 us**: this step failed. I counted nothing for start and L0 and bounded it by 3 us; it is -2.5. The start, -1.3, is not the slots' doing: it is as early with all slots old (25.2 us), and not early with the slots alone (27.7 and 26.8). The mask's load by itself gives 0.6 of it (before_mask); the rest is open. L0, -1.2, is the slots'. I had priced the attends and scores there against the reciprocals, but gave no price at all to moving layer 1's first key projection from slot 3 to 5, which the change names. With all slots old the new tiles have 30.7 us in L0, 3.4 more than the kernel before and 4.5 more than the changed one. The second stretch is 3.3 us longer with the old slots, so the list of DVE's string there was only right because a weight split had left it. In the old tiles the new slots of projection and splits by themselves win 1.5 us in L0 (before_key5), 0.6 of it because no core loses the clock.
- **End of wide1**: the gap 0.84 for 0.7 us, -1.4 for -1.6. The cost that I allowed but did not count, up to 1 us, came: 0.7 in the middle. By late_undo and joined 0.3 us go back with the steps of the pieces and 0.6 with the order of late heads; that a head waits for its stored keys, as I had it, is not shown.
- **Rivals**: the clock did fall. Over the narrow stage it is 0.94 on four cores, among them core 4, and 0.98 to 1.00 on the others, by falls near 26 to 34 us, 55 to 62 and 93. The sum had nothing for it, and it took 2.4 us on the mean of the cores, 1.6 more than in the kernel before; on core 4, with three falls, 4.2. So it cost much of what the tiles won, but did not turn the answer. One fall cost 0.6 to 0.9 us in the changed kernel's first stretch (12.6 us on five cores, 13.2 to 13.5 on three) and up to 1.2 in the second (28.4 on two, up to 29.6 on the others). That is less than the 1.5 to 2 us of the rival, but low7's first stretch (12.0 or 13.5) has its price. The Trainium skill ("TensorE: Matmul & The Clock Gate", "HAM oscillation") has a matmul kernel that waits in every step start each step cold. The fall at 93 us agrees with it on six cores, and so does joined, where work stands in the gap and all eight kept the clock; cores 1 and 6 of the changed kernel kept it behind the same wait.

## What to carry to other kernels

When a change takes work from the engine that bounds a stage and gives it to another, write down that other engine's string of instructions between two hand-overs, and count only that: with 1.5 us less for each reciprocal such strings gave back 6.9 us, and the clock 2 more (recip16), while PE's 19 us of saved matmuls, in the old order of slots, came out as a loss of 0.4% (all_old_slots). Price every moved slot by what stands in the queue behind the moved instruction: a projection that nobody needs yet held PE's scores up for 3.65 us. And a filler only fills a gap if its own buffer is free by then: against the changed kernel the same piece lost 2.8 us or saved 0.8 in one stretch, by the place of one copy on another engine. Before a stretch is compared, sort its cores by whether they kept the clock; the mean mixes the edit with the falls.

## What was not expected of the hardware

The clock's fall is not settled by the length of one gap. At the same place in the first stretch of the changed kernel PE idles 1.59 to 1.60 us on seven cores. Cores 4 and 7 lose the clock there (1.05 and 0.92 us for the next pair of matmuls); the other five keep it, as core 6:

```profile
62.12 0.70 PE L495 MATMUL bank<-cT_hi,kv_hi 128*128 128x512 f32 x2 [1.60 <-DVE early_store L1344]
```

In each of the variants without its split there the stretch takes 12.0 us on some cores and 13.4 to 13.5 on others. And with the mask laid out in full, ACT's first use of x, whose load is queued behind the mask's, came 1.5 us sooner on the mean of the cores (11.3 us for 12.8, one execution each): the late cores, up to 15.17 us, were gone.
